# A graph attention kernel: denominators, s1 columns and factor scaling leave VectorE, and the maximum is taken from turned columns

### What does this kernel compute?

```python
# x (8192, 128) f32, adj (8192, 8192) int32, W (128, 128), a (256, 1)
h0 = jnp.maximum(_layernorm(x, axis=-1), 0.0)
h = h0 @ W
s1 = h @ a[:128, 0]
s2 = h @ a[128:, 0]
e = jax.nn.leaky_relu(s1[:, None] + s2[None, :], negative_slope=0.2)
scores = jnp.where(adj > 0, e, -9e15)
attention = jax.nn.softmax(scores, axis=1)
return x + jax.nn.elu(attention @ h)
```

### What does the change do?

VectorE no longer writes the denominators' columns, the s1 columns and the scaled exponentials; ScalarE does (den_highs, s1_columns, and two copies with a scale), and GpSimd subtracts for the low part of the denominators (den_lows) and negates the maximum. The maximum of s2 is taken in one reduction of the turned columns in place of four of the rows and one that joins them. On VectorE the second turn of s1 and the edges of the second chunk now follow the maximum, the column means come later, and the first masks are made ahead of the second group's factors.

```diff
...
@@ -316,6 +316,15 @@
 
             return 2 * (gr + 1) - lows_dve(gr)
 
+        def den_columns(h, column):
+
+            sets = slice(NJ // NH * h, NJ // NH * (h + 1))
+            return uv[:, sets, :].rearrange("p j (w c) -> p j w c", c=UW)[:, :, :, column]
+
+        def den_values(h):
+
+            return bexp[:, :, NJ // NH * h:NJ // NH * (h + 1)].rearrange("p w j -> p j w")
+
         def low_part(eng, gr, w):
 
             lo = uv[:, NK * gr:NK * gr + NK, UW * w + R:UW * w + R + F]
@@ -387,7 +396,19 @@
 
             pool.wait_ge(s2_step, 1)
             pool.partition_all_reduce(small[:, 1:2], small[:, 0:1], P, RMAX).then_inc(s2max_ready, 1)
+            pool.wait_ge(s2max_ready, 1)
+            pool.tensor_scalar(small[:, 4:5], small[:, 1:2], -1.0, None, ALU.mult).then_inc(s2_step, 1)
+            pool.tensor_scalar(small[:, 5:6], small[:, 1:2], -ALPHA, None, ALU.mult).then_inc(s2_step, 1)
+
+            def den_lows(h):
+
+                pool.wait_ge(den_high, h + 1)
+                pool.tensor_tensor(den_columns(h, R + F), den_values(h), den_columns(h, F), ALU.subtract)\
+                    .then_inc(den_low, 1)
+
             for gr in range(G):
+                if gr % NT == 0:
+                    den_lows(gr // NT)
                 for w in range(1 if gr in LOW_DVE else 2):
                     pool.wait_ge(high_ready, 2 * gr + w + 1)
                     low_part(pool, gr, w).then_inc(low_pool, 1)
@@ -495,7 +516,20 @@
 
             act.activation(small[:, 12:13], small[:, 7:8], ACT.Exp)
             s2_rows(3)
-            signs(0, 0, (1,))
+            signs(0, 0, (1, 2))
+
+            def den_highs(h):
+
+                act.wait_ge(bexp_ready, 3)
+                act.activation(den_columns(h, F), den_values(h), ACT.Copy).then_inc(den_high, 1)
+
+            def s1_columns():
+
+                act.wait_ge(s1bias_ready, XP)
+                for s in range(NS):
+                    rows = slice(32 * s, 32 * s + 32)
+                    ins = act.activation(s1col[rows, :], s1bias[rows, :, s], ACT.Copy)
+                ins.then_inc(s1col_ready, 1)
 
             def high_parts(gr):
 
@@ -509,9 +543,15 @@
             act.activation(bexp[:, 0, :], s2_turned[:, :, 0], ACT.Exp, bias=small[:, 4:5]).then_inc(bexp_ready, 1)
             act.activation(bexp[:, 1, :], s2_turned[:, :, 0], ACT.Exp, bias=small[:, 5:6],
                            scale=ALPHA).then_inc(bexp_ready, 1)
-            signs(0, 0, (2, 3))
+            act.wait_ge(weights_step, 7)
+            act.wait_ge(bexp_ready, 2)
+            act.activation(bscaled[:, :, :], bexp[:, :, :], ACT.Copy, scale=small[:, 8:9]).then_inc(bscaled_ready, 1)
+            signs(0, 0, (3,))
+            act.wait_ge(bscaled_ready, 1)
+            act.activation(bexp[:, :, :], bexp[:, :, :], ACT.Copy, scale=FP16_TOP).then_inc(bexp_ready, 1)
 
             high_parts(0)
+            den_highs(0)
             signs(0, 1, (0,))
             high_parts(1)
             signs(0, 1, (1,))
@@ -525,6 +565,10 @@
             high_parts(6)
             signs(0, 2, (3,))
             high_parts(7)
+            act.wait_ge(h_mm, G // 2)
+            act.wait_ge(mean_mm, 1)
+            den_highs(1)
+            s1_columns()
             high_parts(8)
             signs(0, 3, (0, 1))
             high_parts(9)
@@ -652,6 +696,8 @@
                 dve.tensor_scalar(h_bound[:, :], small[:, 3:4], 1e-30, None, ALU.max).then_inc(weights_step, 1)
                 dve.wait_ge(weights_step, 5)
                 dve.reciprocal(small[:, 6:7], h_bound[:, :]).then_inc(weights_step, 1)
+                dve.wait_ge(weights_step, 6)
+                dve.tensor_scalar(small[:, 8:9], small[:, 6:7], FP16_TOP, None, ALU.mult).then_inc(weights_step, 1)
 
             def s1_turn(i):
 
@@ -672,40 +718,25 @@
                 dve.tensor_copy(by_quarter(s1bias[:, :, :].rearrange("p b s -> p (b s)"), i),
                                 by_quarter(s1b_ps, i)).then_inc(s1bias_ready, 1)
 
-            def s2_largest(i):
+            def s2_largest():
+
+                dve.wait_ge(s2_turned_parts, XP)
+                dve.reduce_max(small[:, 0:1], s2_turned[:, :, 0], AX.X).then_inc(s2_step, 1)
+
+            def s2_turn(i):
 
                 dve.wait_ge(s2_copied, i + 1)
-                dve.reduce_max(small[:, 8 + i:9 + i], s2row[:, 512 * i:512 * (i + 1)], AX.X).then_inc(s2_maxima, 1)
-
-            def s2_turn(i):
-
                 if i == 0:
                     wait_normalised(dve, GP - 1)
                 dve.transpose(s2_turned[:, 16 * i:16 * (i + 1), :].rearrange("p (t k) a -> p t k a", k=NK),
                               s2row[:, 512 * i:512 * (i + 1)].rearrange("p (t b k) -> p t k b", b=32, k=NK))\
                     .then_inc(s2_turned_parts, 1)
 
-            def denominators(h):
-
-                sets = slice(NJ // NH * h, NJ // NH * (h + 1))
-                for w in range(2):
-                    dve.tensor_scalar(uv[:, sets, UW * w + F], bexp[:, w, sets], FP16_TOP, None,
-                                      ALU.mult).then_inc(den_ready, 1)
-                dve.wait_ge(den_ready, 4 * h + 2)
-                for w in range(2):
-                    dve.scalar_tensor_tensor(uv[:, sets, UW * w + R + F], bexp[:, w, sets], FP16_TOP,
-                                             uv[:, sets, UW * w + F], ALU.mult, ALU.subtract)\
-                        .then_inc(den_ready, 1)
-
             def constants():
 
 
-                dve.wait_ge(s1bias_ready, XP)
-                for s in range(NS):
-                    rows = slice(32 * s, 32 * s + 32)
-                    ins = dve.tensor_copy(s1col[rows, :], s1bias[rows, :, s])
-                ins.then_inc(s1col_ready, 1)
                 dve.wait_ge(s1col_ready, 1)
+                dve.wait_ge(s2_step, 3)
                 dve.tensor_scalar(zmax[:, 0, :], s1col[:, :], small[:, 1:2], None, ALU.add).then_inc(s2_step, 1)
                 dve.wait_ge(s2_step, 4)
                 dve.tensor_scalar(zmax[:, 1, :], zmax[:, 0, :], 1.0 - ALPHA, 0.0, ALU.mult, ALU.min)\
@@ -822,41 +853,20 @@
             inverse_roots(2)
             variances(3)
             inverse_roots(3)
-            s2_largest(0)
             s2_turn(0)
             s1_turn(0)
             evacuate((11,))
             s1_copy(0)
             first_edges(0)
             evacuate((13,))
-            s2_largest(1)
             s2_turn(1)
             evacuate((15,))
+            s2_turn(2)
+            s2_turn(3)
+            s2_largest()
+            s1_turn(1)
             first_edges(1)
-            s2_largest(2)
-            s2_turn(2)
-            s2_largest(3)
-            dve.wait_ge(s2_maxima, XP)
-            dve.reduce_max(small[:, 0:1], small[:, 8:12], AX.X).then_inc(s2_step, 1)
-            s2_turn(3)
-            dve.wait_ge(s2max_ready, 1)
-            dve.tensor_scalar(small[:, 4:5], small[:, 1:2], -1.0, None, ALU.mult).then_inc(s2_step, 1)
-            dve.tensor_scalar(small[:, 5:6], small[:, 1:2], -ALPHA, None, ALU.mult).then_inc(s2_step, 1)
-            s1_turn(1)
-            wait_evacuated(dve, G - 1)
-            dve.reduce_sum(colmean[:, :], colsum[:, :], AX.X).then_inc(mean_step, 1)
-            dve.wait_ge(mean_step, 1)
-            dve.tensor_scalar(colmean_rep, ones[:, :], colmean[:, :], 1.0 / N,
-                              ALU.mult, ALU.mult).then_inc(mean_step, 1)
             s1_copy(1)
-
-
-            dve.wait_ge(bexp_ready, 2)
-            dve.wait_ge(weights_step, 6)
-            for w in range(2):
-                dve.tensor_scalar(bscaled[:, w, :], bexp[:, w, :], small[:, 6:7], FP16_TOP,
-                                  ALU.mult, ALU.mult).then_inc(bscaled_ready, 1)
-            dve.wait_ge(bscaled_ready, 2)
 
             def scaled_factors(gr):
 
@@ -875,14 +885,23 @@
                 dve.wait_ge(high_ready, 2 * gr + 2)
                 low_part(dve, gr, 1).then_inc(low_dve, 1)
 
-
+            def column_means():
+
+                wait_evacuated(dve, G - 1)
+                dve.reduce_sum(colmean[:, :], colsum[:, :], AX.X).then_inc(mean_step, 1)
+                dve.wait_ge(mean_step, 1)
+                dve.tensor_scalar(colmean_rep, ones[:, :], colmean[:, :], 1.0 / N,
+                                  ALU.mult, ALU.mult).then_inc(mean_step, 1)
+
+
+            dve.wait_ge(bscaled_ready, 1)
             scaled_factors(0)
+            codes(0, 0)
             s1_turn(2)
-            codes(0, 0)
-            denominators(0)
             low(0)
+            masks(0, 0, first=True)
             scaled_factors(1)
-            masks(0, 0, first=True)
+            column_means()
             s1_copy(2)
             s1_turn(3)
             scaled_factors(2)
@@ -899,8 +918,6 @@
             scaled_factors(6)
             first_edges(2)
             scaled_factors(7)
-            dve.wait_ge(h_mm, G // 2)
-            denominators(1)
             scaled_factors(8)
             codes(0, 2)
             scaled_factors(9)
@@ -1062,7 +1079,7 @@
```

(6 more changed lines are left out.)

### What does the profiler show before the change?

One profiled execution on the slowest core, in us unless ns is written; L12 is line 12 of the kernel. 1 busy time (PEld: TensorE's weight loads), 2 busy tenths in 40 slices (PEclk: granted clock), 3 DMA queues, 4 the chain that ended last, 5 costly groups with the idle time before them and its releaser, 6 DMA issues.

```text
span 995.1 us, 24325 instructions
## 1 busy us (share of the span) xinstructions
PE 953.9 (96%) x8487; PEld 836.9 (84%) x8611; DVE 882.3 (89%) x1202; ACT 639.0 (64%) x806; POOL 726.8 (73%) x1027
## 2 busy tenths in 40 slices
PE   3787999999999999999999999999999999999997
PEld 2466788888888888888888888888888888888886
DVE  7889998998889888988998888988998889889984
ACT  4775776666667766666667766666667766666670
POOL 4357987768886877778887768778877877778800
PEclk9999999999999999999999999999999999999999
DMA  7445698879977988889788879897988987898820
GB/s 227 174 185 214 215 341 304 296 293 318 341 295 253 346 328 294 293 317 339 283 311 293 319 262 343 296 338 277 337 294 297 329 300 291 313 342 300 296 105 16
DMA packets 98749, 281.43 MB, mean 283 GB/s; under 512 B 48432, under 2 KB 64944, under 8 KB 66992
## 3 DMA queue, kind: packets, MB, share of 16 engines
q0 software_dynamic: 76800, 251.84, 69.3%
q1 hardware_dynamic: 21936, 29.44, 8.4%
HBM read 276.89 MB, written 4.19 MB: 282 GB/s over the span
## 4 chain that ended last, share of the span: by engine, by line
PE 88%; DVE 5%; SPq 3%; issue 1%; DMA 1%; ACT 0%; POOL 0%; DVEq 0%
PE acc_plus L1043 44%; PE acc_minus L1044 44%; SPq L261 2%; SPq L275 1%; DVE edge L721 1%; DVE hn L871 1%; DVE plus L754 1%; DMA raw<-in_adj_dram 1%; DVE code L744 0%; POOL uv L323 0%; DVE edge L734 0%; DVE uv_more L871 0%; DVE scaled_plus L871 0%; DVE s1col L706 0%; DVE uv L665 0%
## 5 line engine op out<-in xcount | busy, mean ns | idle before, releaser
L1043 PE MATMUL acc_plus<-uv,plus 128*128 128x258 f16 x4096 | 904.5, 273 | 10.7 <-POOL uv L323 8.5
L1044 PE MATMUL acc_minus<-uv,minus 128*128 128x258 f16 x4096 | 904.4, 273 | 0.0
L269 POOL DMA_DIRECT2D raw<-in_adj_dram x960 | 665.9, 730 | 172.2 <-DVE edge L734 132.1
L412 ACT ACTIVATE code<-s2row,s_now 128x1024 int8<-128x1024 f32 x480 | 508.7, 1136 | 63.6 <-DVE plus L754 62.7
L1043 PEld LDWEIGHTS acc_plus<-uv,plus 128*128 128x128 fp8e4 x4096 | 401.5, 98 | 61.1 <-POOL uv L323 11.8
L1044 PEld LDWEIGHTS acc_minus<-uv,minus 128*128 128x128 fp8e4 x4096 | 401.4, 98 | 48.6
L734 DVE TENSOR_SCALAR edge<-raw 128x4096 uint8<-128x4096 int32 x124 | 280.4, 2303 | 9.2 <-issue 9.2
L754 DVE STREAM_TRANSPOSE plus<-code 128x1024 uint32<-128x1024 uint32 x128 | 159.3, 1245 | 56.1 <-PE acc_minus L1044 51.2
L744 DVE SCALAR_TENSOR_TENSOR code<-code,edge 128x1024 uint32<-128x1024 uint32 x128 | 156.4, 1222 | 8.0
L442 ACT ACTIVATE hn<-hn 128x256 f32<-128x256 f32 x32 | 13.3, 417 | 206.2 <-DVE hn L798 206.2
L759 DVE TENSOR_SCALAR minus<-plus 128x1024 uint32<-128x1024 uint32 x128 | 91.0, 711 | 4.4
(11 more groups left out here) (113 smaller groups left out, 307.4 us busy)
## 6 DMA issues: line engine op xcount, KB each, us to landing
raw<-in_adj_dram POOLq DMA_DIRECT2D x960, 256.0 KB, 4.5
raw<-in_adj_dram SPq DMA_DIRECT2D x64, 128.0 KB
raw<-in_adj_dram SPq DMA_DIRECT2D x32, 256.0 KB
uv<-in_x_dram SPq DMA_DIRECT2D x16, 256.0 KB, 4.9
hn<-in_x_dram SPq DMA_DIRECT2D x32, 128.0 KB, 3.6
out_dram<-hn SPq DMA_DIRECT2D x32, 128.0 KB, 4.1
w_sb<-in_L_gnn_W_dram SPq DMA_DIRECT2D x1, 64.0 KB, 3.3
a_sb<-in_L_gnn_a_dram SPq DMA_DIRECT2D x2, 0.5 KB, 3.8
```

Source lines behind the costliest of these rows:

```text
L269: eng.dma_start(raw_rows[q][32 * g:32 * g + 32, s, :], adj_view[g, q // 2, 2 * (q % 2) + s, n, :, :, :]).then_inc(landed, 16)
L412: act.activation(code[:, slot, s * CC:(s + 1) * CC], s2row[:, h * CC:(h + 1) * CC], ACT.Sign, bias=bias).then_inc(signs_ready, 1)
L1043: pe.matmul(acc_plus[par][:, 0:2 * R], plus8[slot][:, gr % NT, k, :], uv[:, j, 0:2 * R], **ends)
L1044: ins = pe.matmul(acc_minus[par][:, 0:2 * R], minus8[slot][:, gr % NT, k, :], uv[:, j, UW:UW + 2 * R], **ends)
```

### How long did it take before?

| what | value |
|---|---|
| time, median of three (lowest to highest) | 996.28 us (995.88 to 998.19) |
| the profiled execution's own time, its span | 996.89 us, 995.1 us |
| TensorE matmul busy | 953.9 us (96%) |
| VectorE busy | 882.3 us (89%) |
| ScalarE busy | 639.0 us (64%) |
| GpSimd busy | 726.8 us (73%) |
| chain that ended last, by engine | TensorE 88%, VectorE 5%, SyncE's queue 3% |

### Did it help?

The edit hardly moved the run time (+0.38%).

The changed kernel takes 1001.08 us (median of six runs, 999.44 to 1002.20) against 996.55 us for the kernel before in the same runs: 4.53 us slower by the medians. The ratio over the runs, which is not the quotient of the medians, is 1.0038 with a 95% interval of 1.0027 to 1.0049, that is 2.7 to 4.9 us.

What follows compares the result with a forecast made beforehand. Until the first pair of row blocks is summed, VectorE's queue bounds TensorE; from about 110 us, products bound the loop. Gains 2 + 3.3 + 2.7 = 8.0 us, less 1.5 us, gave 989.8 us, range 986.0 to 994.5.

Steps and rivals of the forecast that it cites:

- The step that failed: GpSimd's 9.59 us idle after its reduction across partitions, taken as fixed, would hold first low parts and denominators to about 57 us.
- the strongest way to the other side: GpSimd's gap comes ahead of the two negations, the kernel takes about 999.5 us; slower had a chance of 0.07.
- The price of the slip: With GpSimd's gap ahead of the two negations, ScalarE's exponentials slip by about 9 us.
- the later savings: On VectorE, the second half of the denominators (3.3 us) and the s1 columns (2.7 us) go; 7 us returned after a slip.
- The early part: First factor scaling on VectorE moves from 50.96 to about 49.3 us; of the early gain about 2 us is kept.
- new handovers and for products that take the room: Between engines and on TensorE before the loop: 1.5 us taken off the 8.0 us gain.

### Why was the prediction wrong?

The prediction said faster, 989.8 us, and the kernel became 4.5 us slower. The main cause is the move of the two negations of the maximum to GpSimd: they come behind 8.22 us in which GpSimd does nothing, and the exponentials, the factors and the first products hang on them. With the negations alone put back on VectorE the changed kernel took 992.32 us, 8.76 us less than with them on GpSimd; with the negations alone moved, the kernel before went from 996.59 to 1003.31 us.

- **The step that failed.** The prediction saw that GpSimd is idle for 9.59 us after its reduction across partitions, took this gap as fixed, and said that it "would still hold the first low parts, and now the first denominators". It put the gap behind the negations. The gap stands ahead of the first operation of another kind behind the reduction, whichever that is: ahead of the low part before (57.19 us), ahead of the first negation after the change (54.27 us). With the negations left on VectorE what the prediction described did come about: the gap stood ahead of the first denominators, and the first product began at 58.11 us in the profiled execution, where it had said 58.5. The prediction named the gap ahead of the negations as the strongest way to the other side and gave slower 7 in 100. Its 9 us of slip less 7 us returned make about 998.3 us, and not the 999.5 that it wrote. The row of the trace before could be read for that way: the gap began at the end of the reduction, ScalarE, which it names as releaser, was done by 52.91 us, and the change put an operation just there.

- **The price of the slip.** It was given as about 9 us ahead of the later savings. Measured by the medians, moving the negations costs 8.8 us in the changed kernel and 6.7 us in the kernel before. The two do not differ beyond their intervals, each about 2 us either way, and in the profiled executions the order is the other one, 6.2 and 7.8 us. The savings that were to return 7 us of it returned less, which the next two points tell.

- **The later savings.** The second half of the denominators and the s1 columns were put at 3.3 and 2.7 us, from the start of their rows to the end. With both put back on VectorE, and the negations there too, the kernel took 994.88 us in place of 992.32, so they are worth 2.6 us together (3.2 by the ratios to the kernel before). The mechanism was right and the size was not: most of these rows was delay from GpSimd's operations at the same time. In the kernel before, the fastest of the denominators' copies took 222 ns and the slowest 1104 ns with the same shape; with the fastest records of its kind for each of the eight operations (two at 222 ns, two at 315, four at 196), the rows of 6.0 us come to an estimated 1.9 us of VectorE's own work. Taken away, they leave the delay to their successors: two operations on zmax of 0.20 and 0.19 us take 1.16 and 1.21 us. A new wait of 1.05 us for TensorE took some more.

- **The early part.** About 2 us were counted as kept from the earlier factors. The kernel with the negations on VectorE and both later moves undone stands 1.5 us below the kernel before (994.88 against 996.40 us; 1.8 by the ratio), so this term was about right. For new handovers and for products that take the room, 1.5 us were taken off. The handover of the scaled factors from ScalarE cost no wait: without the negations on GpSimd, VectorE had none for them. What the others cost was not measured by itself.

In sum, the early part and the two later moves gained about 4 us (4.3 with the negations on VectorE, in place of the 6.5 that were forecast), and the negations on GpSimd took 8.8 away, which leaves the kernel 4.5 us slower. The terms are differences along one row of kernels and must add up; the check from outside is the kernel before, where the negations alone cost 6.7 us. VectorE's busy time fell by 6.7 us and that did not help, for in the stretch that counted VectorE was waiting.

### What carries over to other kernels?

An idle stretch for which the profile names no releaser, or one that was done long before, may belong to a place in that engine's queue; before an operation is put there, ask what it would do with the stretch ahead of it, above all when it is small and everything hangs on it. Behind a reduction across partitions on GpSimd, leave its short successors to another engine and let GpSimd's own next work, with slack, stand there. And when the saving of a move is read from rows, take the fastest record of the same shape as the operation's own price: what is above it may be a neighbour's, and stays behind when the operation goes.

### What did the runs show of the hardware?

GpSimd does nothing for 8.22 to 9.59 us between a reduction across partitions and its next operation of another kind, in the five kernels with one such reduction; in the one with two reductions in a row it was 6.44 us behind the second (8.91 us from the end of the first) and 0.10 us between them. In the changed kernel with the negations on VectorE it was idle for 8.77 us ahead of the reduction as well. The Trainium skill, in "GPSIMD Engine Reference", section 2.1 Instruction dispatch, says that the first call to a freshly loaded kernel pays about 6 us with no visible instruction in the profile; the gaps here would agree in kind and are longer, and no run here shows the load itself.

Some small operations of VectorE took about 1 us more where GpSimd's subtractions ran (1.16 us in place of 0.20) and ended 0.05 us after the subtraction did (88.78 against 88.73 us). The Trainium skill, in "GPSIMD Engine Reference", section 1 Specifications, says that GpSimd shares its interfaces to SBUF with VectorE, with contention for VectorE's instructions in a 2-port mode or with two inputs from SBUF; these rows agree that VectorE is delayed, but do not show by which path.

The long wait also took TensorE's clock down. Windows of the changed kernel (stretch: us, busy of the matmuls and their number, granted clock, DMA share, GB/s):

```profile
50.00:54.00 4.00, 0.52 (x5) 1.00 0.50 196
54.00:58.00 4.00, 0.00 (x0) 0.67 0.49 169
58.00:62.00 4.00, 2.69 (x12) 0.50 0.47 169
```

TensorE is idle from 50.5 to 59.3 us; the granted clock is 1.00 until 54, 0.67 from 54 to 58 and 0.50, the lower of its levels (1.2 GHz), from 58 to 62 us; from 62 to 66 us it is 0.55 on average. In the kernel before it fell too, but for less long: 0.60 from 50 to 54 us, and 1.00 from 54 to 70. In the changed kernel the eight small products that spread s1 take 1.89 us from 59.31 us on, and 0.96 us at the full clock. What this adds to the loss was not measured by itself. In the kernel before with the negations moved, the start of the loop slipped by 7.7 us (its first masks of the second pair at 121.46 us against 113.75) and the first factors by 6.6.
